# New slots for attention's side operations, each on the engine it had

**Trace summary.** One profiled execution on the slowest core, in us unless ns is written; L12 is line 12 of the kernel. 1 busy time (PEld: TensorE's weight loads), 2 busy tenths in 40 slices (PEclk: granted clock), 3 DMA queues, 4 the chain that ended last, 5 costly groups with the idle time before them and its releaser, 6 DMA issues.

```text
span 896.4 us, 20061 instructions
## 1 busy us (share of the span) xinstructions
PE 796.9 (89%) x6472; PEld 483.3 (54%) x6472; DVE 604.6 (67%) x1224; ACT 557.5 (62%) x970; POOL 467.4 (52%) x432
## 2 busy tenths in 40 slices
PE   0478898989999899897989999997999999999995
PEld 0112233323323333232326788886888888888884
DVE  4788888978879798899924557553555555555553
ACT  3369789788887888866794454542444444444442
POOL 4475546787877888786642665222233222222222
PEclk9999999999989999997999999998999999999998
DMA  8585756866657675674265699998996778484832
GB/s 167 154 212 170 195 125 226 180 216 138 187 203 177 216 156 176 195 159 165 78 218 203 191 256 299 256 307 215 250 258 166 203 211 257 77 241 58 243 47 24
DMA packets 105955, 167.52 MB, mean 187 GB/s; under 512 B 54688, under 2 KB 83232, under 8 KB 101280
## 3 DMA queue, kind: packets, MB, share of 16 engines
q1 hardware_dynamic: 92448, 148.76, 59.1%
q0 software_dynamic: 13440, 17.90, 10.5%
HBM read 119.75 MB, written 42.55 MB: 181 GB/s over the span
## 4 chain that ended last, share of the span: by engine, by line
PE 44%; ACT 4%; POOL 4%; DVE 3%; issue 3%; DMA 3%; SPq 1%; POOLq 0%; ACTq 0%; DVEq 0%
PE ps L1374 9%; PE ps L1376 8%; PE ps L1378 8%; PE ps L1392 4%; PE ps L1394 4%; PE ps L1396 4%; PE ps L1297 3%; POOL slots L473 2%; ACT probs L842 2%; PE ps L1282 1%; DVE neg_max L973 1%; DMA slots<-fill 1%; DMA out<-y,aim 1%; PE ps L1269 1%; PE ps L1325 1%
## 5 line engine op out<-in xcount | busy, mean ns | idle before, releaser
L973 DVE TENSOR_REDUCE neg_max<-ps 128x2 f16<-128x1024 f32 x256 | 309.1, 1221 | 44.3 <-PE ps L1269 39.9
L842 ACT ACTIVATE probs<-ps 128x1024 f32<-128x1024 f32 x256 | 258.8, 1024 | 64.8 <-PE ps L1282 64.3
L769 POOL DMA_INDIRECT out<-y,aim x72 | 113.1, 1571 | 247.8 <-DVE y L1200 167.8
L1374 PE MATMUL ps<-zt,w 128*128 128x256 f16 x792 | 217.7, 275 | 6.9 <-DMA w<-w_parts 5.1
L1376 PE MATMUL ps<-zt,w 128*128 128x256 f16 x792 | 217.5, 275 | 0.0
L1378 PE MATMUL ps<-zt,w 128*128 128x256 f16 x792 | 217.4, 274 | 0.0
L876 ACT ACTIVATE silu<-ps 128x256 f32<-128x256 f32 x216 | 82.5, 382 | 193.4 <-PE ps L1378 189.0
L1181 DVE SCALAR_TENSOR_TENSOR hid<-ps,silu 128x256 f32<-128x256 f32 x216 | 91.7, 425 | 138.2 <-ACT silu L876 134.1
L1297 PE MATMUL ps<-probs,v_ext 128*32 128x512 f32 x1024 | 141.5, 625 | 5.1 <-ACT heads L910 4.1
L1269 PE MATMUL ps<-k_stack,q_stack 48*128 48x512 f16 x512 | 106.2, 414 | 36.2 <-ACT probs L842 17.0
L1282 PE MATMUL ps<-q_stack,k_stack 49*128 49x512 f16 x512 | 103.8, 403 | 7.3 <-DVE neg_max L973 7.1
(11 more groups left out here) (127 smaller groups left out, 950.3 us busy)
## 6 DMA issues: line engine op xcount, KB each, us to landing
w<-w_parts SPq DMA_DIRECT2D x36, 1408.0 KB
w<-w_parts SPq DMA_DIRECT2D x36, 768.0 KB
w_in<-in_w SPq DMA_DIRECT2D x16, 704.0 KB, 5.2
v_ext<-in_v SPq DMA_DIRECT2D x8, 1024.0 KB, 5.6
k_stack<-k SPq DMA_DIRECT2D x48, 128.0 KB, 5.3
q_stack<-qt SPq DMA_DIRECT2D x48, 128.0 KB, 5.0
w_in<-in_w SPq DMA_DIRECT2D x8, 768.0 KB, 6.0
w_parts<-w_hi SPq DMA_DIRECT2D x16, 352.0 KB, 2.3
```

What stands on the lines that cost most here:

```text
L769: nc.gpsimd.indirect_dma_start(out=out, out_offset=bass.IndirectOffsetOnAxis(ap=aim[frm][:, t, 0:1].bitcast(U32), axis=0), in_=y[frm][:, t ...
L842: nc.scalar.activation(probs[g % 2][:, j:j + 2, k, :], pair_banks[PLACE["exp", u] % 3], ACT.Exp, scale=0.25).then_inc(s_exp, 1)
L973: nc.vector.tensor_reduce(neg_max[b % 2][:, i, c:c + 3:2], pair_banks[PLACE["max", u] % 3], AX.X, ALU.max, negate=True).then_inc(s_red, 1)
L1374: nc.tensor.matmul(dst, w[:, kk, 1, cols], z16[:, kk, :], start=(kk == 0), stop=False)
```

**Old kernel.**

| what | value |
|---|---|
| median of three runs | 900.25 us (897.75 to 901.27) |
| span of the profiled execution | 896.4 us |
| TensorE matmul busy | 796.9 us (89%) |
| VectorE, ScalarE, GpSimd busy | 604.6, 557.5, 467.4 us |
| 300 to 350 us: TensorE, VectorE, ScalarE, GpSimd busy | 44.71, 42.93, 41.87, 40.28 us of 50 |
| 400 to 430 us: TensorE busy, granted clock | 24.10 us of 30, 0.83 |
| 500 to 600 us: TensorE busy | 97.83 us of 100 |

**Task.**

```python
def _L0_xattn_ref(x, cond_k, cond_v, w_proj, b_proj):      # x 8 x 512 x 256, 16 heads of 16
    q = x.reshape(B, T, H, d) * scale
    k = cond_k.reshape(B, S, H, d) * scale
    v = cond_v.reshape(B, S, H, d)
    scores = jnp.einsum('bthd,bshd->bhts', q, k)
    w = jax.nn.softmax(scores.astype(jnp.float32), axis=-1)
    out = jnp.einsum('bhts,bshd->bthd', w, v).reshape(B, T, W)
    return out @ w_proj.T + b_proj
...
def _L0_ffn_ref(x, Wg, W1, W2, W3):                         # 8 experts, 2 for each token, hidden 682
    gate_logits = jnp.einsum('bsd,ed->bse', x, Wg)
    top_v, top_i = jax.lax.top_k(gate_logits, TOP_K)
...
    gating = jax.nn.softmax(sparse_logits, axis=-1)
    h1 = jnp.einsum('bsd,ehd->bseh', x, W1)
    h2 = jnp.einsum('bsd,ehd->bseh', x, W2)
    hidden = jax.nn.silu(h1) * h2
    expert_out = jnp.einsum('bseh,edh->bsed', hidden, W3)
    return jnp.einsum('bsed,bse->bsd', expert_out, gating)
x = x + _L0_xattn_ref(_layernorm(x, axis=-1), ctx_1024, ctx_1024, L0_xattn_w_proj, L0_xattn_b_proj)
x = x + _L0_ffn_ref(_layernorm(x, axis=-1), L0_ffn_Wg, L0_ffn_W1, L0_ffn_W2, L0_ffn_W3)
```

**Change tried.** Only constants change. On each engine, operations of the same slot keep the order of that engine's loop body.

```diff
-AT_CHOOSE = 44
-AT_CLEAR = -13
+AT_CHOOSE = 47
+AT_CLEAR = -17
-AT_K_LO = -4
+AT_K_LO = -7
-AT_PICK = 49
+AT_PICK = 47
-AT_Q_LO = -11
-AT_Q_PARTS = -4
-AT_SCATTER = 50
+AT_Q_LO = -10
+AT_Q_PARTS = -5
+AT_SCATTER = 48
-AT_W_LO = (3, 7, 14)
-AT_W_OUT = (1, 9, 13)
-AT_X2_OUT = 32
+AT_W_LO = (0, 8, 14)
+AT_W_OUT = (-2, 7, 12)
+AT_X2_OUT = 33
-AT_X_NORM = (-14, -15, -16, -14)
-AT_X_RES = 16
-AT_X_ROOT = -14
+AT_X_NORM = (-14, -17, -16, -15)
+AT_X_RES = 18
+AT_X_ROOT = -16
-AT_Z_LO = 40
+AT_Z_LO = 43
-AT_Z_ROOT = 36
-STEP_LN2 = (124, 138, 145, 146, 147)
-STEP_PREP = (-98, -96, -94, -92, -79)
+AT_Z_ROOT = 37
+STEP_LN2 = (130, 136, 143, 145, 145)
+STEP_PREP = (-96, -96, -91, -84, -79)
```

More of the change, by code:

```diff
@@ L127 @@
 STEP_TOP_INDEX = 173
-HALF_MISC = sorted([(-23, 'turn_q', 0), (-20, 'turn_q', 1), (10, 'max', 0), (16, 'max', 1), (24, 'max', 2), (33, 'max', 3), (39, 'heads', 0), (43, 'heads', 1), (49, 'heads', 2), (55, 'turn', 0), (57, 'heads', 3), (59, 'turn', 1), (61, 'project', 0), (63, 'project', 1), (66, 'project', 2), (69, 'project', 3), (77, 'turn_z', 1), (79, 'turn_z', 0), (83, 'logits', 0), (85, 'turn_l', 0), (94, 'prefix', 0)])
+HALF_MISC = sorted([(-23, 'turn_q', 0), (-20, 'turn_q', 1), (8, 'max', 0), (16, 'max', 1), (24, 'max', 2), (33, 'max', 3), (39, 'heads', 0), (43, 'heads', 1), (49, 'heads', 2), (55, 'turn', 0), (57, 'heads', 3), (59, 'turn', 1), (61, 'project', 0), (63, 'project', 1), (66, 'project', 2), (67, 'project', 3), (77, 'turn_z', 0), (79, 'turn_z', 1), (83, 'logits', 0), (85, 'turn_l', 0), (94, 'prefix', 0)])
 FIRST, LAST = -27, PER * (B - 1) + 51
@@ L139 @@
 AT_EARLY_LOAD = AT_MAX_ROW + 13
-AT_ADD = (4, 8)
+AT_ADD = (2, 2)
 LAST = max(LAST, (EARLY_HALF + EARLY * PIECES + AT_ADD[-1]) // 2 + 1)
```

**After the run.** New time over old: 0.9958, so close to no change.

| what | before | after |
|---|---|---|
| median | 899.14 us (897.75 to 901.27, 6 runs) | 895.22 us (892.71 to 896.94, 6 runs) |
| ratio | | 0.9958 (95% interval 0.9942 to 0.9974) |
| span of the profiled execution | 896.4 us | 891.5 us |
| first tile of the experts' stage | 472.70 us | 467.35 us |
| mean granted clock of TensorE, mean of the runs | 0.978 (24 runs beside later kernels) | 0.983 (6 runs) |

The first experts' tile starts 5.35 us sooner and the span is 4.9 us shorter, so the gain is made before it, in the attention stage. The best ruler there is the prefix product, once a batch: its times, from the two timelines, give the length of each round. Rounds 1 to 4 hold the waits for q's low halves, at about 197, 252, 308 and 361 us in before; round 5 holds the early expert table, a row of small operations of VectorE that work out which tiles belong to which expert.

What follows compares the result with a forecast made beforehand. The attention stage, about 53 us a batch with TensorE nearly full and visibly waiting only for GpSimd, was taken as the bound. GpSimd's savings were absorbed, leaving 0.2 us a batch, under 2 us in all: 899 us, between 890 and 908.

Steps and rivals of the forecast that it cites:

- GpSimd's loop is the same: Attention stage, prefix product to q's low halves: GpSimd's order unchanged, 1.53 us wait stays; gain 0.2 us a batch, under 2 in all.
- Two waits of GpSimd go: GpSimd's queue: two swapped pairs save 2.1 us of the 3.30 us ScalarE wait and remove the 2.09 us VectorE wait.
- the third weight chunk waits for its load: GpSimd's split: load issued at 264.64 takes about 6.0 us, so the split begins at about 270.6, not 267.7.
- The selection was to be there: End of GpSimd's choice of experts: selection at about 281, before the prefix product of 282.70.
- The rival: Prefix product: third chunk over 2 us late, TensorE waits 1 to 2 us in seven batches, 909 us; no separate chance given.
- ScalarE waits about 0.9 us for the roots: After the prefix product: x normalisation one slot sooner, about 0.9 us waiting, absorbed by the wait for q's low halves.
- A TensorE with fewer holes would keep its full clock: TensorE: the other way, fewer holes keep its clock full and a few us come back; no separate chance given.
- Most new numbers leave an engine's order as it was: All engines' slot numbers: most leave the order unchanged, so instructions start at the same time; two pairs swap on GpSimd.
- within 0.5%: Whole kernel: time within 0.5% of before, chance 0.44; faster by over 0.5% 0.28, slower by over 0.5% 0.28.

**Why the prediction held in its number and missed in its main term.**

The main cause of the measured 3.9 us (899.14 to 895.22 us, ratio 0.9958) is that TensorE ran less of the attention stage's middle rounds at half clock and stood less at the early expert table. A round is one batch, from one prefix product of TensorE (the one that follows the choice of experts) to the next; the five rounds that were read took 276.1 us before and 270.5 after, at a mean granted clock of 0.96 and 0.99. There are two sources, and the put-backs show that the change needs both.

In the fifth round, a small operation of VectorE for the early expert table no longer runs into GpSimd's multiply, and TensorE, which waits for VectorE's maxima behind it, stands 1.58 us there in place of 2.75. That round took 57.5 us before and 53.6 after, and in all ten kernels that were traced it took 52.9 to 53.6 us with VectorE's new order and 57.4 to 61.0 with the old one. With only TensorE's and VectorE's order put back, the kernel after took 903.22 us.

In rounds one to four, TensorE comes later to its wait for q's low halves (it stands there once a round until GpSimd has made them) and stands there shorter. This source is as large, but it offsets a loss: TensorE's and VectorE's new order alone made these four rounds 223.5 us long in its trace, against 218.6 before, and with ScalarE's new slots and the rest of the change they took 216.9. With only ScalarE's normalisation of x put back into its old slots, the kernel after took 897.85 us, the time of the kernel before (ratio 1.0004, 0.9981 to 1.0026).

Point by point:

- **GpSimd's loop is the same, so a batch at full clock takes the same time, with a gain of at most 0.2 us.** Right. Such a batch takes 53.4 us before and 53.5 us after: about 25.3 us from the prefix product until GpSimd has q's low halves, and 28.15 us of TensorE from there to the next prefix product. GpSimd's new order alone gave no gain (901.85 us, ratio 1.0047).
- **Two waits of GpSimd go, and the third weight chunk waits for its load.** Right: 3.30 and 2.09 us of waiting went, and the chunk waited 2.81 us for its load in the batch that was read. The selection was to be there about 1.7 us before the prefix product; it came 0.15 us before it. The prediction had read its distance from a round in which TensorE ran at half clock for about 7 us; at full clock the product is there 2 us sooner, while the load takes what it took.
- **The rival, TensorE waiting at the prefix product for the choice of experts, 1 to 2 us in each of seven batches.** It came at one of the eight prefix products: GpSimd waited 5.49 us for the chunk's load and TensorE stood 1.04 us. It was over-sized, not wrong.
- **ScalarE waits about 0.9 us for the roots, and the wait for q's low halves absorbs it.** Half right, and here the prediction failed. ScalarE waited 0.76, 0.75, 1.41 and 0.76 us, and the end of the wait for q did not move. But the absorbed time was counted as nothing, and the gain hangs on it: it brings TensorE 0.5 to 1.1 us later to that wait (23.5 or 24.1 us after the prefix product, against 23.0 with the old slots), since part of the idle time now lies some 5 us behind the prefix product (0.69 to 1.35 us of waiting for ScalarE there, 0.27 before).
- **A TensorE with fewer holes would keep its full clock, and a few us would come back.** Named, and left out of the sum; this is the term that was mis-sized. The prediction put it at nothing. In the first two rounds of before the granted clock behind the wait was 0.52 and 0.55 over 6 to 7 us, and the round took 56.1 and 55.6 us in place of 53.4. How much it costs in the kernel before was measured by itself: with six spare matmuls, whose result nothing reads, ahead of that wait in four batches and nothing else changed, the kernel took 890.77 us in place of 897.9 (ratio 0.9933, 0.9909 to 0.9957), and these batches took 53.4 to 53.8 us. The Trainium skill, "TensorE: Matmul & The Clock Gate", section "What's actually happening", says that the clock gate is set by how busy TensorE has been recently and lets through half of the pulses or all. The fall after a wait, and its absence where the wait was filled, agree with it.
- **Most new numbers leave an engine's order as it was.** The prediction followed this up for GpSimd alone. On VectorE the table's steps stand elsewhere among the statistics and the projection, and that is worth 3.9 us in the round with the table: 57.5 us before, 53.6 after. There the subtraction of 8 columns took 3.12 us and ended 0.03 us after GpSimd's multiply; after, it took 0.17 us. The Trainium skill, "SBUF — State Buffer", section "Who interferes with whom", says that a VectorE instruction with two SBUF inputs contends with a GpSimd instruction that reads SBUF, for ports that only one of them can hold at a time. The length and the common end agree. The section also says that the order of issue decides who blocks; here the one that was held is recorded as started 0.54 us before the multiply, so the trace does not bear that part out.

So the predicted 899 us lay 4 us above the measured time, and "within 0.5%" fits the ratio of 0.9958, though its interval reaches to 0.9942. That the band was hit is in part luck: the mechanism that was argued moves nothing, as argued, and the gain came from a term that the sum had left at zero and that happened to be worth less than 0.5%. Where the spare matmuls kept the clock up behind these waits, the ratio was 0.9933, outside the band.

What stays open: which waits lose the clock, and so how much of the gain of rounds one to four is the shorter wait. In the kernel before a wait of 2.18 us kept it and one of 1.53 us lost it; in the kernel after three waits of 1.65 to 1.94 us kept it and one of 1.67 us lost it. In the traces of the nine kernels without spare matmuls, half clock followed 14 of the 15 waits of 2 us and longer, but also 14 of the 21 shorter ones. A shorter wait makes the loss rarer, but it isn't a switch: with TensorE's and VectorE's order put back the waits were as short as after, and three of four still lost the clock. Nor was it settled why GpSimd's new order alone is 4 us slower, or whether it helps once the others are in: the new order of TensorE, VectorE and ScalarE without it took 896.29 us (ratio 0.9980, 0.9957 to 1.0002).

**What to carry to other kernels.**

Where an engine waits once a loop for another, compare the loop's best rounds first, at full clock: if they are as long in both kernels, look for the difference in the rounds that are longer, where the clock fell or a hole opened. A wait that absorbs a delay can still be worth shortening for TensorE's sake, by work that comes later or by spare matmuls: here the spare matmuls brought 0.67%, more than the new schedule's 0.42%. Parts of a schedule are not to be judged one by one: alone, GpSimd's order lost 0.47%, TensorE's with VectorE's and SyncE's gave no difference that can be told, and yet either of the two put-backs took the whole gain.

**What the runs showed of the hardware.**

- Waits of TensorE as short as 1.5 us (1.42 us in the kernel with the crowded table), in a stage where it is busy nine tenths of the time, were followed by stretches of 3 to 7 us at half clock (two score matmuls 0.61 us in place of 0.39). Not every such wait was.
- Small operations of VectorE took the length of GpSimd's. With the table's steps crowded together, three of them ended with GpSimd's multiply, cast and subtraction one after the other (2.23, 1.00 and 2.57 us in place of about 0.2), and TensorE stood 6.69 us. A reduction of VectorE between them took its 0.25 us in the middle of the cast.
- The subtraction that was held for 3.12 us is shown as started at 402.65 us, 0.54 us ahead of GpSimd's multiply, while GpSimd was still issuing its last scatter transfer (402.21 to 403.17). The same subtraction took 0.17 us in the kernel after, where it started 0.20 us into such a transfer and not 0.44 us. With the table's steps crowded it started 0.55 us into one, which a further transfer followed and not the multiply, and took 0.17 us as well. No run here tells what makes that difference.
